# A recommendation tower on one core: the last chunk selects three more tables by one-hot matmuls, and the last two perceptron passes are arranged anew

### Which function is being tuned?

```python
# ids (2048, 26), r_dense_features x (2048, 128), 26 tables of 1000, 1250, 12500 or 125000 rows x 128
e = stack([tbl_f[ids[:, f]] for f in range(26)], axis=1)           # (2048, 26, 128)
combined = concatenate([x[:, None, :], e], axis=1)                   # (2048, 27, 128)
inter = einsum('bfd,bgd->bfg', combined, combined)[:, triu(k=1)]     # 351 products of pairs
h = concatenate([x, inter, x], axis=1)                               # (2048, 607)
h = maximum(h @ W_top1 + b_top1, 0)                                  # 512
h = maximum(h @ W_top2 + b_top2, 0)                                  # 256
y = h @ W_top3                                                       # (2048, 1)
```

### What does the change do?

In chunk 7, tables 12, 14 and 15 are no longer gathered. They are picked in two further turns, one of table 12 alone (10 picks, 256 columns) and one of tables 14 and 15 (10 picks, 512 columns). Their data is loaded during tile 14 into SBUF that has come free by then (`hidden`, an `emb` slot); ScalarE's cast and VectorE's subtraction are two events now, placed between picks, and write over the halves of tables that are no longer needed. Tiles 14 and 15 have four gather units of 4, 4, 4 and 3 tables. The perceptron of chunk 6, which stood beside the gathers of tile 15, now begins behind the last gram, with its evictions on VectorE. Chunk 7's perceptron runs once with 256 columns; its pairs still come back in two halves of 128 columns. It has its own dense input `x_last`.

```diff
-TURNS = [([8, 9], 8), ([10, 13], 8), ([19, 21], 8), ([0, 1], 10)]
+TURNS = [([8, 9], 8), ([10, 13], 8), ([19, 21], 8), ([0, 1], 10), ([12], 10), ([14, 15], 10)]
+NT, LAST_NT = 4, len(TURNS)
...
-UNIT_SIZES = [4, 4, 4, 3, 3]
+def unit_sizes(t):
+    return [4, 4, 4, 3] if t >= TILES - CHUNK_TILES else [4, 4, 4, 3, 3]
...
 def filler(t):
...
+        if t == TILES - 2:
+            n = len(PICKED)
+            return (picks[:2] + gram + picks[2:7] + [("cast", n)] + picks[7:12] + [("split", n)] + picks[12:16]
+                    + [("cast", n + 1)] + picks[16:20] + [("split", n + 1), ("cast", n + 2)] + picks[20:])
         return picks[:4] + gram + picks[4:]
...
-    one, two, three = layers(q)
     split = [("pairs", q, k) for k in range(PAIR_TILES)]
     if t == TILES - 1:
-        return split + gram + one + two
+        picks = [("pick", CHUNKS - 1, n) for n in range(PICKS, LAST_PICKS)]
+        return picks[:4] + [("split", len(WHOLE) - 1)] + picks[4:] + gram + split
...
     out += [("gram", TILES - 1, b) for b in range(GRAM_BATCHES)] + [("write",)]
-    one, two, three = layers(LAST_Q)
-    out += layers(LAST_Q - 1)[2] + [("pairs", LAST_Q, k) for k in range(PAIR_TILES)] + one
-    out += [("dense",)] + two + three
+    one, two, three = layers(MID_Q)
+    out += one + [("half", 0, k) for k in range(PAIR_TILES)] + [("dense",)] + two
 
     for k in range(PAIR_TILES):
-        out += [("pairs", LAST_Q + 1, k), ("sums", k)]
-    return out + sum(layers(LAST_Q + 1)[1:], [])
+        out += [("half", 1, k), ("sums", k)]
+    return out + three + sum(layers(LAST_Q)[1:], [])
...
             def bounce_tile():
...
-                sp.wait_ge(mlp_ready, ACCS * (LAST_Q - 1) + H1_TILES)
-                sp.dma_start(x_mlp[:, :], x_p[:, (CHUNKS - 1) * CHUNK:]).then_inc(x_mlp_in, 16)
+                sp.wait_ge(pairs_split, PAIR_TILES * LAST_Q)
                 sp.wait_ge(scratch_out, 16 * SCRATCH_DMAS * CHUNKS)
...
+                    if t == TILES - 2:
+                        for turn in range(NT, LAST_NT):
+                            load_ids(CHUNKS - 1, turn)
+                        sp.wait_ge(mlp_ready, ACCS * MID_Q)
+                        load_table(len(PICKED))
+                        sp.wait_ge(gram_ready, GRAM_BATCHES * t)
+                        for n in turn_tables(LAST_NT - 1):
+                            load_table(n)
+                        sp.dma_start(x_last, x_p[:, LAST_Q * CHUNK:]).then_inc(x_last_in, 16)
                     bounce(t // 2 - 1)
...
             def cast_table(n):
                 act.wait_ge(table_in[n], 16)
+                if n >= len(PICKED):
+                    act.wait_ge(one_hot_used, PICKS * (CHUNKS - 1) + freed_after(WHOLE[n]))
                 nc.scalar.copy(table_half(0, n), raw_tables[n]).then_inc(high_split, 1)
...
+            def split_half(j, k):
+                of = slice(j * TILE, (j + 1) * TILE)
+                if j == 0 and k == 0:
+                    dve.wait_ge(mlp_ready, ACCS * MID_Q + H1_TILES)
+                split(raw_pairs[:, k, of], k, pairs[:, 0, k, of], pairs[:, 1, k, of],
+                      PAIR_TILES * (LAST_Q + j) + k)
```

More of the change, by code:

```diff
@@ L34 @@
 GRAM_BATCHES = GROUPS // BATCH_GROUPS
-TURNS = [([8, 9], 8), ([10, 13], 8), ([19, 21], 8), ([0, 1], 10)]
-PICKED = [f for of_turn, _ in TURNS for f in of_turn]
+TURNS = [([8, 9], 8), ([10, 13], 8), ([19, 21], 8), ([0, 1], 10), ([12], 10), ([14, 15], 10)]
+NT, LAST_NT = 4, len(TURNS)
+PICKED = [f for of_turn, _ in TURNS[:NT] for f in of_turn]
+EXTRA = [f for of_turn, _ in TURNS[NT:] for f in of_turn]
+WHOLE = PICKED + EXTRA
 PARTS_OF = {f: parts for of_turn, parts in TURNS for f in of_turn}
-GATHERED = [f for f in range(TABLES) if f not in PICKED]
-NT = len(TURNS)
+GATHERED = [f for f in range(TABLES) if f not in WHOLE] + EXTRA
 PICK_ITEMS = [(turn, part) for turn, (_, parts) in enumerate(TURNS) for part in range(parts)]
-PICKS = len(PICK_ITEMS)
-PICK_END = [sum(parts for _, parts in TURNS[:turn + 1]) for turn in range(NT)]
+PICK_END = [sum(parts for _, parts in TURNS[:turn + 1]) for turn in range(LAST_NT)]
+PICKS, LAST_PICKS = PICK_END[NT - 1], PICK_END[LAST_NT - 1]
+ALL_PICKS = PICKS * (CHUNKS - 1) + LAST_PICKS
 PART_KINDS = sorted(set(PARTS_OF.values()))
-PART_AT = {f: sum(PARTS_OF[g] for g in PICKED[:n]) for n, f in enumerate(PICKED)}
+PART_AT = {f: sum(PARTS_OF[g] for g in of[:n]) for of in (PICKED, EXTRA) for n, f in enumerate(of)}
 ALL_PARTS = sum(PARTS_OF[f] for f in PICKED)
@@ L50, with picks_of, turns_until, freed_after @@
 ID_SLOTS = 6
-UNIT_SIZES = [4, 4, 4, 3, 3]
-NU = len(UNIT_SIZES)
-UNIT_END = [sum(UNIT_SIZES[:u + 1]) for u in range(NU)]
-UNITS = [GATHERED[UNIT_END[u] - UNIT_SIZES[u]:UNIT_END[u]] for u in range(NU)]
+def picks_of(c):
+    return LAST_PICKS if c == CHUNKS - 1 else PICKS
+def turns_until(c):
+    return NT * (c + 1) + (LAST_NT - NT if c == CHUNKS - 1 else 0)
+def freed_after(f):
+    end = PART_AT[f] + PARTS_OF[f]
+    return PICK_END[max(turn for turn in range(NT) for g in TURNS[turn][0] if PART_AT[g] < end)]
+def unit_sizes(t):
+    return [4, 4, 4, 3] if t >= TILES - CHUNK_TILES else [4, 4, 4, 3, 3]
+def unit_tables(t, u):
+    first = sum(unit_sizes(t)[:u])
+    return GATHERED[first:first + unit_sizes(t)[u]]
+UNITS = [(t, u) for t in range(TILES) for u in range(len(unit_sizes(t)))]
 ROW_SLOTS = 5
@@ L71 @@
 MLP_ITEMS = [(acc, k) for acc in range(ACCS) for k in range(LAST_K[acc] + 1)]
-SPANS = [(c * CHUNK, CHUNK) for c in range(CHUNKS - 1)] + [((TILES - 2 + j) * TILE, TILE) for j in range(2)]
-LAST_Q = len(SPANS) - 2
+LAST_Q = CHUNKS - 1
+MID_Q = LAST_Q - 1
 SCRATCH_DMAS = 2 * MEMBERS
@@ L95, in columns @@
     kind, which = event[0], event[1:]
-    if kind == "pairs":
+    if kind in ("pairs", "cast", "split"):
         return 0
@@ L102, in columns @@
     q, (acc, k) = which
-    return (3 if acc < H1_TILES and k > 0 else 4) * SPANS[q][1]
+    return (3 if acc < H1_TILES and k > 0 else 4) * CHUNK
 def layers(q):
@@ L123, in filler @@
     q = (t - 3) // 2
-    one, two, three = layers(q)
     split = [("pairs", q, k) for k in range(PAIR_TILES)]
     if t == TILES - 1:
-        return split + gram + one + two
+        picks = [("pick", CHUNKS - 1, n) for n in range(PICKS, LAST_PICKS)]
+        return picks[:4] + [("split", len(WHOLE) - 1)] + picks[4:] + gram + split
+    one, two, three = layers(q)
     return picks[:1] + split + gram + one + picks[1:3] + two + picks[3:] + three
 def schedule():
-    out = [("table", n) for n in turn_tables(0)]
-    for u in range(NU):
+    out = [(what, n) for n in turn_tables(0) for what in ("cast", "split")]
+    for u in range(len(unit_sizes(0))):
         out.append(("unit", 0, u))
@@ L138, in schedule @@
             picks = [("pick", 0, n) for n in range(PICK_END[u - 1] if u else 0, PICK_END[u])]
-            tables = [("table", n) for n in turn_tables(u + 1)] if u + 1 < NT else []
+            tables = [(what, n) for n in turn_tables(u + 1) for what in ("cast", "split")] if u + 1 < NT else []
             out += picks[:2] + tables + picks[2:]
@@ L226, in build @@
             raw_tables.append(home[:, at:at + PARTS_OF[f] * DIM])
+        raw_tables.append(hidden[:].rearrange("r m n -> r (m n)")[:, CHUNK:CHUNK + PARTS_OF[EXTRA[0]] * DIM])
+        late = emb[:, (TILES - 3) % EMB_SLOTS].rearrange("d q f s -> d (q f s)")
+        for n, f in enumerate(EXTRA[1:]):
+            raw_tables.append(late[:, n * max(PART_KINDS) * DIM:n * max(PART_KINDS) * DIM + PARTS_OF[f] * DIM])
+        late_at = 2 * max(PART_KINDS) * DIM
+        x_last = late[:, late_at:late_at + CHUNK]
+        late_rows = [late[0:1, late_at + (1 + i) * CHUNK:late_at + (2 + i) * CHUNK] for i in range(2)]
         raw_wp = hidden[0:PAIR_ROWS].rearrange("r m n -> r (m n)").rearrange("r (k n) -> r k n", k=PAIR_TILES)
@@ L237, in build @@
         turn_ps = [pb(f"turn_ps{i}") for i in range(2)]
-        last_sums = [bank[:, 0:TILE] for bank in [unit_ps, row_bank] + turn_ps]
+        last_sums = [bank[:, 0:CHUNK] for bank in [unit_ps, row_bank] + turn_ps]
         index_in = [sem(f"index_in{i}") for i in range(2)]
         ids_in = [sem(f"ids_in{i}") for i in range(ID_SLOTS)]
-        table_in = [sem(f"table_in{n}") for n in range(len(PICKED))]
+        table_in = [sem(f"table_in{n}") for n in range(len(WHOLE))]
         high_split, low_split = sem("high_split"), sem("low_split")
@@ L277, in landed @@
         def landed(n):
-            return 16 * sum(UNIT_SIZES[m % NU] for m in range(n % ROW_SLOTS, n + 1, ROW_SLOTS))
+            return 16 * sum(len(unit_tables(*UNITS[m])) for m in range(n % ROW_SLOTS, n + 1, ROW_SLOTS))
         def first_row(s):
@@ L413, in _ @@
             read_last(sp, 2)
-            for q in range(LAST_Q - 1, LAST_Q + 2):
-                store(q)
-            sp.wait_ge(y_out, 16 * len(SPANS))
+            store(MID_Q)
+            store(LAST_Q)
+            sp.wait_ge(y_out, 16 * CHUNKS)
         @block.gpsimd
         def _(pool):
```

(35 more changed lines are left out.)

151 lines of the change are left out of this document (70 added, 81 removed).

### What does the profiler show before the change?

The page is one execution under the profiler, slowest core; times in us unless marked ns, Lnnn a source line. Parts: engine busy times, 40 slices in busy tenths (PEclk is TensorE's granted clock), DMA queues, the critical chain, the costliest instruction groups (busy, mean ns, idle before and its releaser), DMA issues.

```text
span 398.9 us, 9363 instructions
## 1 busy us (share of the span) xinstructions
PE 342.2 (86%) x4000; PEld 315.6 (79%) x4000; DVE 201.8 (51%) x351; ACT 136.0 (34%) x285; POOL 277.8 (70%) x292
## 2 busy tenths in 40 slices
PE   0677997989979899798979899899949999879887
PEld 0576996969869798787879798888849998868686
DVE  2799993531749045651749035841719255720231
ACT  3234333233433435143323325243413435332301
POOL 5777777777777777777777777777777777776000
PEclk9988999798998999899999989999979999998996
DMA  6899245655366612773296713654395712644120
GB/s 184 244 305 249 80 92 88 154 142 92 67 150 158 102 53 79 193 115 89 64 148 160 102 53 76 177 131 92 66 156 141 115 53 63 157 114 104 31 41 2
DMA packets 62579, 46.68 MB, mean 117 GB/s; under 512 B 41845, under 2 KB 56405, under 8 KB 62538
## 3 DMA queue, kind: packets, MB, share of 16 engines
q1 hardware_dynamic: 51064, 26.82, 34.3%
q0 software_dynamic: 9216, 18.89, 17.3%
q10 hardware_dynamic: 2258, 0.37, 0.6%
HBM read 38.69 MB, written 7.36 MB: 115 GB/s over the span
## 4 chain that ended last, share of the span: by engine, by line
POOL 41%; PE 24%; issue 15%; DMA 13%; DVE 4%; SPq 2%; ACT 0%; POOLq 0%
POOL rows L428 41%; DMA rows<-tbl,index 11%; PE mlp_ps L526 9%; PE turn_ps L475 8%; PE unit_ps L441 3%; PE gram_ps L458 3%; DMA stage<-tbl 2%; DVE one_hot L684 2%; SPq L334 2%; DVE halves L690 1%; PE turn_ps L545 1%; PE unit_ps L545 0%; POOLq L180 0%; PE row_bank L545 0%; ACT halves L647 0%
## 5 line engine op out<-in xcount | busy, mean ns | idle before, releaser
L428 POOL DMA_INDIRECT rows<-tbl,index x288 | 277.6, 964 | 89.8 <-issue 85.0
L684 DVE TENSOR_TENSOR one_hot<-ids_sb,row_bank 128x512 fp32r<-128x512 int32 x272 | 167.1, 680 | 135.0 <-PE turn_ps L475 132.1
L475 PE MATMUL turn_ps<-one_hot,halves 128*128 128x256 f32 x1088 | 158.4, 302 | 7.8 <-DVE one_hot L684 7.7
L475 PEld LDWEIGHTS turn_ps<-one_hot,halves 128*128 128x128 f32 x1088 | 146.7, 204 | 9.9 <-DVE one_hot L684 8.3
L575 ACT COPY emb<-unit_ps 128x512 f32<-128x512 f32 (+1 forms) x80 | 47.4, 593 | 106.1 <-PE unit_ps L441 103.7
L441 PE MATMUL unit_ps<-eye_sb,rows 128*128 128x128 f32 x288 | 50.3, 296 | 36.9 <-DMA rows<-tbl,index 36.9
L441 PEld LDWEIGHTS unit_ps<-eye_sb,rows 128*128 128x128 f32 x288 | 34.3, 149 | 45.7 <-DMA rows<-tbl,index 29.9
L458 PEld LDWEIGHTS gram_ps<-emb 128*54 128x54 f32 x2048 | 55.0, 131 | 11.0 <-ACT emb L575 7.0
L458 PE MATMUL gram_ps<-emb 128*54 128x54 f32 x2048 | 59.1, 216 | 5.4 <-ACT emb L580 4.4
L526 PE MATMUL mlp_ps<-pairs,wp 117*128 117x256 f32 (+1 forms) x288 | 48.8, 315 | 2.0 <-DVE pairs L709 1.9
L526 PEld LDWEIGHTS mlp_ps<-pairs,wp 117*128 117x128 f32 x288 | 41.1, 203 | 4.7 <-DVE pairs L709 3.1
(11 more groups left out here) (36 smaller groups left out, 52.1 us busy)
## 6 DMA issues: line engine op xcount, KB each, us to landing
ids_sb<-picked_ids SPq DMA_DIRECT2D x32, 256.0 KB, 6.5
gram_scratch<-stage SPq DMA_DIRECT2D x28, 182.2 KB
rows<-tbl,index POOLq DMA_INDIRECT x288
stage<-tbl SPq DMA_DIRECT2D x6, 512.0 KB, 8.6
raw_pairs<-gram_scratch SPq DMA_DIRECT2D x21, 117.0 KB
emb<-tbl SPq DMA_DIRECT2D x2, 640.0 KB, 13.9
gram_scratch<-stage SPq DMA_DIRECT2D x28, 42.2 KB
x_tile<-x_t SPq DMA_DIRECT2D x16, 64.0 KB
```

Source lines behind the costliest of these rows:

```text
L428: nc.gpsimd.indirect_dma_start(out=rows[:, n % ROW_SLOTS, a, :], out_offset=None, in_=tables[f], in_offset=bass.IndirectOffsetOnAxis(ap=in ...
L475: last = nc.tensor.matmul(turn_ps[(NT * c + turn) % 2][:, a * CHUNK:(a + 1) * CHUNK], halves[:, half, at:at + DIM], one_hot[:, (PICKS * c ...
L684: nc.vector.tensor_tensor(one_hot[:, i % RING, 0:size], ids_sb[:, slot, 0:size], row_ps[:, at:at + 1].broadcast_to([P, size]), ALU.is_equa ...
```

### How fast was the old version?

| | |
|---|---|
| time, median of 3 runs | 404.59 us (404.19 to 405.03) |
| profiled execution: its own time / its span | 400.68 / 398.9 us |
| busy in the span: PE, DVE, ACT, POOL | 342.2, 201.8, 136.0, 277.8 us |
| last gather's data transposed by PE | from 369.74 us |
| last gram's eviction begins | 374.58 us |
| PE busy, granted clock, 340 to 350 us | 8.79 of 10 us, 1.00 |
| PE busy, granted clock, 350 to 360 us | 7.37 of 10 us, 0.90 |
| PE busy, granted clock, 386 to 392 us: the last sums | 5.60 of 6 us, 0.73 |
| chain that ended last: POOL, PE, issue, DMA, DVE | 41, 24, 15, 13, 4% of the span |

### Faster or slower?

New time over old: 1.0135, so slower.

The changed kernel takes 405.07 us (median of 20 executions), the kernel before, run beside it, 403.11 us (median of 20). The ratio, which is taken over the fast executions alone (17 of the 20 after, 9 of the 20 before), is 1.0135, with a 95% interval of 1.0097 to 1.0173, while the two medians of all executions are only 1.96 us or 0.49% apart. So the change is slower; how much slower lies between 0.5% and 1.35% (2 to 5.4 us), because the executions of the kernel before spread from 396.88 to 408.38 us and those after from 402.04 to 409.17. Sizes are therefore taken from the runs, and the traces are used for mechanisms.

What follows compares the result with a forecast made beforehand. Gathers on GpSimd paced the kernel before; now VectorE, TensorE and SyncE's serial scratch trip would bound it: last sums near 387 us, span about 401, 2 us over 398.9, so 406.7, less about 1 us: 405.6 us, range 400.5 to 410.5.

Steps and rivals of the forecast that it cites:

- VectorE and TensorE cannot follow that fast: Last chunk: one-hots, subtractions and matmuls lag the earlier gathers; VectorE has 25 us of work plus a 4 us pause.
- bring the last one forward by 7.5 us: GpSimd, last chunk: 30 gathers instead of 36, so the last lands 7.5 us earlier, near 362 us instead of 369.7.
- 25 us of work from 331.4 us: VectorE, last chunk: 25 us of work plus the 4 us gram pause, so one-hots end near 360.5 us.
- tile 14's gram near 366.5, tile 15's near 370: After one-hots end near 360.5 us: tile 14's gram near 366.5 us, tile 15's near 370, not 374.6.
- a row of 1024 columns to 1280: VectorE's three added subtractions of 1280 columns: 1.25 x 1232 ns each, 4.6 us together.
- 20.5 us from the first write of tile 14 to the last sums: Serial scratch trip on SyncE's queue: tile 14's gram near 366.5 us, tile 15's writes near 378, last sums near 387.
- One microsecond was taken off: Tail: a TensorE kept busier may hold its clock for about 1 us more, so 405.6 us instead of 406.7.
- 36 matmuls: Last sums on TensorE: 36 matmuls of 256 columns at 0.16 us each take 5.8 us.
- second layer: Last perceptron, double width: about 3.8 us at the full clock, what the narrow one took at a granted 0.74.
- third layer of chunk 6: Chunk 6's perceptron on TensorE, behind the 36 matmuls of the last sums: 1.0 us.
- the way to 410 us: Late tables, whose casts stand in ScalarE's queue ahead of the evictions, would push to 410 us; no chance of its own given.

Runs made afterwards that it cites:

- perceptron part alone: Changed kernel with eight picked tables and five gather units as before, no late tables, only the perceptron changes kept; ratio to the kernel before 1.0078, median 404.52 us.
- small loads: Changed kernel with the three late tables loaded with 128 of their 1280 columns each, all other work whole; ratio to the kernel before 1.0079, median 405.05 us.

### Why was the prediction right on the side and short on the size?

**The main cause of the outcome, slower by 1.35% (0.5% by the medians of all executions).** It is the work that the three picked tables add to VectorE: ten one-hots of 512 columns and ten of 256 (about 10 us), and three subtractions of 1.49 us. VectorE has no free time from 348.0 to 363.5 us, and TensorE waits 2.9 us for its one-hots there. With the added one-hots cut to 64 columns and the subtractions to a tenth, and nothing else touched, the kernel takes 0.9938 of the time before instead of 1.0135 (by the medians, 2.2 us less than before instead of 2.0 us more). With the subtractions alone cut it takes 1.0018; what the one-hots cost beside them (0.9938 against 1.0018) is not clear of the intervals. The prediction named VectorE as the limit ("VectorE and TensorE cannot follow that fast"), and that held. A second cause adds to it: the order of the scratch trip on SyncE's queue, told below, with which changed alone the ratio is 1.0039.

**The gathers gained less than forecast.** Six gathers less were to bring the last one forward by 7.5 us, to land near 362 us. In the trace it begins at 363.38 instead of 366.91 us, 3.5 us earlier: each of the three subtractions held up a gather, 2.8 us together, and the last chunk's gathers had begun 1.3 us later. With the subtractions cut short the last gather begins at 359.72 us, 7.2 us earlier. The forecast had no term for this. It cost nothing that the traces show, since TensorE used the last rows only at 372.65 us and did not wait for them.

**The count of VectorE's work was right, its idle time was not.** Forecast were 25 us of work from 331.4 us plus 4 us of pause for the gram of tile 13, so the last one-hot at 360.5 us. In the trace the work is 25.7 us (the sum of its rows from 331.52 us on) and the pause 3.88, but the last one-hot ends at 365.93. The missing 4.8 us are nearly all one pause of 4.45 us, in which TensorE waited 4.1 us for gathered rows and so freed no one-hot buffer. The gram of tile 14 was evicted at 373.3 us, not 366.5: 5.4 us of the difference are there at the last one-hot, the other 1.4 us come between it and the eviction (7.4 us, forecast 6.0). This is the step that failed: "tile 14's gram near 366.5, tile 15's near 370". The wait for gathered rows stood at nothing in it. Tile 15's eviction began at 378.85 us, but SyncE's queue was not free for its writes before 385.34. How far the step failed depends on the execution. Another execution with the same program up to there waited 2.0 us and sent the first write out at 371.5 us, and one with only the subtractions shortened did not wait and sent it at 365.9.

For the price of one instruction the forecast scaled a row of 1024 columns to 1280 and took 1.54 us; 1.49 was measured. The Trainium skill ("VectorE: DVE Perf Modes", section "The TRN2 errata") gives (N + 151) / 0.96 ns for an fp32 `tensor_tensor` add. Taken for a subtraction and a compare as well, that is an estimate of 1.491 us for 1280 columns and 0.69 us for 512. By that the trace agrees: 1.49 and, for a one-hot that stands alone, 0.69 us.

**The serial trip through scratch was priced well.** On SyncE's one queue tile 14's gram is written to DRAM, lands and is read back, and only then tile 15's is written. Forecast were 20.5 us from the first write of tile 14 to the last sums (366.5 to 387); 19.1 us were measured, and 19.7 to 19.9 us in the four variants with less load or less VectorE work, whose first writes went out between 362.5 and 369.5 us. So the last sums follow that gram one for one. That this order is a cost of its own was seen but not added up: with tile 15's writes put ahead of tile 14's reads on SyncE's queue, nothing else changed, the ratio falls from 1.0135 to 1.0039 (by the medians 1.9 us). The trip is 1.2 us shorter and the sums behind it 1.5 us.

**TensorE did not hold its clock.** One microsecond was taken off for a tail that keeps TensorE busier. The opposite happened: it waits 2.1 us for tile 15's pairs, and the 36 matmuls of the last sums then run at a granted 0.72 and take 6.0 us; 5.8 us was forecast for them at 0.16 us each, and 4.5 us is what they take at 1.00. So that number came out by luck: the price of one was too high and the clock too low. The kernel before had the same low clock in its last sums (0.73), so nothing is won there. The second layer behind them does gain: it ran at a granted 0.54 before (3.61 us, rows of 128 columns; the prediction names 0.74) and at 1.00 now, so that double the columns take no longer, as forecast.

**The perceptron part alone is a loss as well.** Without the added picks it takes 1.0078 of the time before (2.2 us by the medians, as much as the whole change). Of this 1.8 us is a half clock in the last gram (5.18 instead of 3.43 us), because nothing fills the time beside the last gathers; in the whole change the picks fill it. So the costs of the two parts do not add up to that of the change. The prediction had no separate sum for this part, it stood in "36 matmuls" and "second layer", whose times came out: the third layer of chunk 6 and the second layer together took 4.67 us, 4.8 us was forecast.

**The late tables as a loss of their own** were named as the way to 410 us, by casts that hold up ScalarE. The casts did not wait long: the first ran right behind the eviction ahead of it. With a tenth of the load the ratio went from 1.0135 to 1.0079 with overlapping intervals, the median did not move (405.05 us), and with VectorE's work already cut the loads made no difference (0.9939 against 0.9938). The loads can't be told from the spread between executions; how much of the 4 us stall in the profiled one is theirs stays open.

**The numbers of the forecast.** 405.6 us forecast and 405.07 measured agree better than the reasoning deserves; that is luck in part. The forecast started from 404.59 us of three executions, where twenty gave 403.11; as a change, 0.25% was forecast and 0.5% (medians) to 1.35% (ratio) measured. In the profiled execution the wait for gathered rows accounts for most of the difference. How long the wait is in the median execution no trace shows, so for the runs the size stays explained in part only.

### What carries over to other kernels?

When work is moved from the engine that sets the pace (here the gathers of GpSimd) to others, sum the load of each receiving engine in that stretch alone: VectorE was at 51% over the span before and at 100% where the work went. Events of an engine that is full there can cost their whole duration, however small the instruction: 3.6 us of subtractions were worth 4.7 us by the ratio and 1.8 us by the medians. Look also at what else such an instruction stops, as each subtraction held up a gather here. And where one queue issues a serial store and load, look at what stands between the last producer and its store: to send the last stores ahead of earlier loads gave 0.5% (medians) to 1% (ratio) here for one moved line. Last, when executions of one kernel spread by 2 to 3%, look at the medians of all of them beside the ratio before giving a small effect a size.

### What did the runs show of the hardware?

- A gather on GpSimd that meets a subtraction of two SBUF operands on VectorE lasts until 0.81 to 0.82 us after that subtraction ends. So it was for all three in the changed kernel (gathers of 2.20, 1.61 and 1.83 us instead of 0.94), for all three with small loads (1.47, 1.60, 1.83) and for all three with the other queue order (1.09, 1.61, 1.83). With subtractions of 128 columns no gather of that stretch takes more than 1.10 us. Beside the one-hots, which read one operand from PSUM, gathers stay at 0.94 us.
- The wait for gathered rows differs between executions. The same instructions up to that point, with the same 2 MB of loads, cost TensorE 4.1, 3.9, 2.0 and 0 us of waiting in four profiled executions, and 1.8 and 0 us in two with a tenth of the loads. The longest took 9.0 us from the start of the unit's last gather to its use, where the last gather of the kernel before took 2.8 us. In the order 4.1, 3.9, 2.0, 0 the first table load was issued 0.1 us before the unit's last gather, and 0.1, 0.7 and 2.9 us after it. That the loads delay gathers issued beside them is a guess from these four; no run set the distance by itself.
- A wait of 2.1 us of TensorE was followed by a granted clock of 0.72 in the next 6 us, waits of 2.9 to 3.0 us in four other runs by 0.57 to 0.74, and waits of 1.0 us in two runs by 1.00. The length of that wait alone does not decide it: the kernel before had waited 0.83 us only and fell to 0.73. The Trainium skill ("TensorE: Matmul & The Clock Gate", section "HAM oscillation") describes bursts of matmuls that are throttled to half rate again behind waits for DMA. The trace of the perceptron part alone agrees with that, 0.50 over 12.4 us in which TensorE waited for gathered rows again and again and was busy for less than half of the time.
- After the last of SyncE's writes to scratch was issued, 3.2 us passed until the first read could go (379.55 to 382.78 us, and 3.18 us for tile 15), and 2.4 us more until the pairs could be split. The issue of the write, 0.8 us, is in the 3.2, so that about 2.4 us are left for its landing. The Trainium skill ("DMA: Bandwidth & Descriptors", section "Anatomy of one DMA") gives about 2 us as the fixed part of a DMA that GpSimd issues, most of it the receipt of the write in its target. These writes are issued by SyncE, and their 2.4 us are near that figure.
